# A two-layer graph network: who scales the normalized nodes, and in what order the work between the layers stands

## The edit

The x1 scaling moves from VectorE (`tensor_scalar`) to ScalarE (`activation` with scale and bias), ahead of that chunk's placement. VectorE makes all one-hots and works chunk 0 ahead of the index chain; TensorE places chunk 0 between the first two products of that chain. Three waits on earlier sums stand in the gathers. Two transposes use other PSUM banks. SyncE reads the windows of groups 0 to 3 between the stores of xw, each behind the stores that it needs; the first four stores count on semaphores of their own. The memset and the picks and keys of groups 0 and 1 stand ahead of the wait for the last placement.

```diff
@@ -277,7 +277,7 @@
         VALS = MANY + GK
         VG = GK * SL * NV
         vals_of = lambda s: s_ps[:, s, VALS:VALS + SB // 2 * VG]
-        rel_banks = [z_ps[:, 0, :], z_ps[:, 1, :], m1_ps[:, 0, :]]
+        rel_banks = [t_ps[:, 1, :], s_ps[:, 1, :], t_ps[:, 0, :]]
 
         lasts_v = lambda c: s_ps[:, c % 2, 0:CH * (TA + 1)].rearrange("p (h k) -> p h k", k=TA + 1)
         end_ps, in_col_ps, col_full_ps = s_ps[:, 1, 0:H], s_ps[:, 0, 0:H], s_ps[:, 0, H:2 * H]
@@ -427,9 +427,12 @@
             for s in range(UN):
                 pool.wait_ge(run_st[s], 16 * IT)
             pool.wait_ge(vals_ps, G)
-            for h in range(H):
-                pool.indirect_dma_start(rows[:, h, :], None, seg_tab[:, :],
-                                        IOA(ap=end_i[:, h:h + 1], axis=0)).then_inc(seg_ld[chunk_of[h]], 16)
+            for c, cols in enumerate(norm_cols):
+                if c >= 2 and c % 2 == 0:
+                    pool.wait_ge(x1_sum, c - 1)
+                for h in range(cols.start, cols.stop):
+                    pool.indirect_dma_start(rows[:, h, :], None, seg_tab[:, :],
+                                            IOA(ap=end_i[:, h:h + 1], axis=0)).then_inc(seg_ld[c], 16)
 
             pool.wait_ge(fat_zero, 1)
 
@@ -523,12 +526,21 @@
             sp.wait_ge(rel_st, 32)
             for r in range(UN):
                 rows1(r)
-            for b in range(HX // GT):
+            def xw_store(b):
                 sp.wait_ge((xw_even, xw_odd)[b % 2], b // 2 + 1)
-                sp.dma_start(xw_tab.rearrange("(h p) d -> p h d", p=P)[:, b * GT:(b + 1) * GT, :], xw[:, b * GT:(b + 1) * GT, :]).then_inc(xw_st, 16)
-            sp.wait_ge(xw_st, 16 * (HX // GT))
+                sp.dma_start(xw_tab.rearrange("(h p) d -> p h d", p=P)[:, b * GT:(b + 1) * GT, :], xw[:, b * GT:(b + 1) * GT, :]
+                             ).then_inc(x_ld[b] if b < UN else xw_st, 16)
+
+            for b in range(UN):
+                xw_store(b)
             for g in range(UN):
+                for b in range(UN + 2 * g, UN + 2 * g + 2):
+                    xw_store(b)
+                sp.wait_ge(x_ld[g], 32)
                 windows(xw_tab, g)
+            for b in range(3 * UN, HX // GT):
+                xw_store(b)
+            sp.wait_ge(xw_st, 16 * (HX // GT - UN))
             for g in range(UN, G):
                 sp.wait_ge(fat_ps, GK * (g - UN + 1))
                 sp.sem_inc(sp_waited, 1)
@@ -674,13 +686,15 @@
                 cols = norm_cols[c]
                 nc.scalar.activation(std[:, cols], mv[:, cols, 1], ACT.Sqrt, bias=eps[:]).then_inc(std_done, 1)
 
-            roots(0, 0)
-            for c in range(NC):
+            for c, cols in enumerate(norm_cols):
+                roots(0, c)
+                act.wait_ge(rstd_done, c + 1)
+                for h in range(cols.start, cols.stop):
+                    last = nc.scalar.activation(x1[:, h, :], x1_sums[:, h, :], ACT.Identity, bias=shift_by[:, h:h + 1], scale=rstd[:, h:h + 1])
+                last.then_inc(x1_done, 1)
                 for b in range(NB):
                     if chunk_of[batch(b)[-1]] == c:
                         place(1, b)
-                if c + 1 < NC:
-                    roots(0, c + 1)
 
             for b in range(0, HX // GT, 2):
                 act.wait_ge(xw_ps, b + 1)
@@ -1058,6 +1072,21 @@
             V.tensor_scalar(lots[:], many[:], ROUND, ROUND, ALU.add, ALU.subtract).then_inc(lots_done, 1)
             dve.wait_ge(lots_done, 1)
             one_hots(range(min(H, hot_late)))
+            for k in range(UN):
+                dve.wait_ge(run_st[k], 16 * IT)
+            one_hots(range(hot_late, H))
+
+            def x1_chunk(c):
+                cols = norm_cols[c]
+                dve.wait_ge(seg_ld[c], 16 * NORM[c])
+                for h in range(cols.start, cols.stop):
+                    last = V.scalar_tensor_tensor(x1_sums[:, h, :], rows[:, h, :], full[:, h:h + 1], x_sb[:, h, :], ALU.mult, ALU.add)
+                last.then_inc(x1_sum, 1)
+                dve.wait_ge(x1_sum, c + 1)
+                moments(c, x1_sums[:, cols, :])
+                scales(0, c)
+
+            x1_chunk(0)
             dve.wait_ge(firsts_ps, 1)
             V.tensor_copy(firsts[:], firsts_bank)
             link(V.tensor_scalar(moved[:], firsts_bank[0:NBK], -1.0, float(FR), ALU.mult, ALU.add))
@@ -1093,21 +1122,8 @@
                 dve.wait_ge(rel_ps, k + 1)
                 n = min(GE, -(-SL * K // P) * P - k * GE)
                 V.tensor_copy(rel_rows[:, k * GE:k * GE + n], bank[:, 0:n]).then_inc(rel_rows_done, 1)
-            for k in range(UN):
-                dve.wait_ge(run_st[k], 16 * IT)
-            one_hots(range(hot_late, H))
-            for c, cols in enumerate(norm_cols):
-                dve.wait_ge(seg_ld[c], 16 * NORM[c])
-                for h in range(cols.start, cols.stop):
-                    last = V.scalar_tensor_tensor(x1_sums[:, h, :], rows[:, h, :], full[:, h:h + 1], x_sb[:, h, :], ALU.mult, ALU.add)
-                last.then_inc(x1_sum, 1)
-                dve.wait_ge(x1_sum, c + 1)
-                moments(c, x1_sums[:, cols, :])
-                scales(0, c)
-                dve.wait_ge(rstd_done, c + 1)
-                for h in range(cols.start, cols.stop):
-                    last = V.tensor_scalar(x1[:, h, :], x1_sums[:, h, :], rstd[:, h:h + 1], shift_by[:, h:h + 1], ALU.mult, ALU.add)
-                last.then_inc(x1_done, 1)
+            for c in range(1, NC):
+                x1_chunk(c)
 
 
             def picks(i, r):
@@ -1144,16 +1160,25 @@
                 cols = norm_cols[c]
                 V.tensor_tensor(acc[:, cols, :], acc[:, cols, :], bl_bc[:, :].unsqueeze(1).to_broadcast([P, NORM[c], D]), ALU.add).then_inc(res_done, 1)
 
+            dve.wait_ge(x1_done, NC)
+            V.memset(fat[:, :, SL * KW:], 0.0).then_inc(fat_zero, 1)
+            for r in range(2):
+                picks(0, r)
+                keys(0, r)
             dve.wait_ge(placed, 2 * H)
             dve.wait_ge(late_ld, 32)
-            V.memset(fat[:, :, SL * KW:], 0.0).then_inc(fat_zero, 1)
+            for r in range(2):
+                later_blocks(0, r)
             for b in range(1, HX // GT, 2):
                 dve.wait_ge(xw_ps, b + 1)
                 V.tensor_copy(xw[:, b * GT:(b + 1) * GT, :], by_block(place_ps[b % len(place_ps)])).then_inc(xw_odd, 1)
             for r in range(UN):
-                step1(0, r)
+                if r >= 2:
+                    step1(0, r)
                 bias_added(r)
-            dve.wait_ge(xw_st, 16 * (HX // GT))
+            dve.wait_ge(xw_st, 16 * (HX // GT - UN))
+            for b in range(UN):
+                dve.wait_ge(x_ld[b], 32)
             for c in range(CH):
                 V.tensor_scalar(node_row[:, c * CN:(c + 1) * CN], iota_n[:], float(c * CN), None, ALU.add).then_inc(rows_numbered, 1)
             with dve.Fori(1, IT) as i:
@@ -1411,6 +1436,13 @@
 
             pe.wait_ge(lots_done, 1)
             mm(firsts_bank, lhsT=after_w[:], rhs=lots[:], start=True, stop=True).then_inc(firsts_ps, 1)
+            def placed_of(c):
+                pe.wait_ge(x1_done, c + 1)
+                for b in range(NB):
+                    if chunk_of[batch(b)[-1]] == c:
+                        place(1, b)
+
+            placed_of(0)
             pe.wait_ge(sums_done, 1)
             mm(begin_bank, lhsT=after[0:NBK, 0:NBK], rhs=total[:, K - 1:K], start=True, stop=True).then_inc(begin_ps, 1)
             pe.wait_ge(moved_done, 1)
@@ -1421,15 +1453,15 @@
 
             pe.wait_ge(rel_split, 1)
             for k, bank in enumerate(rel_banks):
+                if k == 2:
+                    pe.wait_ge(pairs_done, 1)
                 for a in range(k * GE, min((k + 1) * GE, SL * K), P):
                     n = min(P, SL * K - a)
                     last = nc.tensor.transpose(bank[0:n, a - k * GE:a - k * GE + P], rel_f[:, a:a + n], ident[:])
                 last.then_inc(rel_ps, 1)
 
-            pe.wait_ge(rel_rows_done, len(rel_banks))
-            for b in range(NB):
-                pe.wait_ge(x1_done, chunk_of[batch(b)[-1]] + 1)
-                place(1, b)
+            for c in range(1, NC):
+                placed_of(c)
             pe.wait_ge(placed, 2 * H)
             for b in range(HX // GT):
                 if b >= len(place_ps):
```

## The program it belongs to

```python
h = x @ W1 + b1
e = concatenate([h[dst], h[src] - h[dst]], axis=-1)
m = relu(relu(e @ W2 + b2) @ W3 + b3)
x = layernorm(x + relu(segment_max(m, dst)))
AX = segment_sum(edge_weight[:, None] * x[dst], src)
out = layernorm(x + einsum('nd,od->no', AX, W) + b)
```

## The kernel as it stood

| what | value |
|---|---|
| median of 3 runs | 2231.81 us (2230.67 to 2232.26) |
| profiled execution, own time / span of its trace | 2234.59 us / 2232.8 us |
| busy over the span: TensorE, VectorE, GpSimd, ScalarE | 82%, 72%, 58%, 38% |
| first of the 49 gathers begins | 1145.69 us |
| index chain on VectorE, firsts to rel_rows | 1152.23 to 1166.39 us |
| sums of chunk 0 / chunk 1 begin | 1168.98 / 1176.36 us |
| product with W begins (all columns placed) | 1230.12 us |
| last block of xw copied | 1244.61 us |
| first message matmuls of layer 1 begin | 1251.97 us |

### Profiler output for the unedited kernel

One profiled execution on the slowest core, in us unless ns is written; L12 is line 12 of the kernel. 1 busy time (PEld: TensorE's weight loads), 2 busy tenths in 40 slices (PEclk: granted clock), 3 DMA queues, 4 the chain that ended last, 5 costly groups with the idle time before them and its releaser, 6 DMA issues.

```text
span 2232.8 us, 62039 instructions
## 1 busy us (share of the span) xinstructions
PE 1823.6 (82%) x15568; PEld 1634.7 (73%) x15568; DVE 1615.4 (72%) x4450; ACT 839.2 (38%) x2385; POOL 1287.5 (58%) x1300
## 2 busy tenths in 40 slices
PE   7868888778887878877854799999999997989884
PEld 7856666666666666666633799999999997888884
DVE  4677888887888888888887555555555556888887
ACT  1623333333333333333312466666666661000003
POOL 6377777777777777777756266666666661000000
PEclk9889999999999999999965899999999999999997
DMA  4466666666666666666631578788878887888884
GB/s 127 132 169 176 186 177 181 178 174 176 178 179 179 176 180 177 179 179 173 182 77 40 181 249 256 249 254 255 252 248 260 259 246 251 262 263 270 261 270 155
DMA packets 534341, 447.34 MB, mean 200 GB/s; under 512 B 64731, under 2 KB 499383, under 8 KB 534240
## 3 DMA queue, kind: packets, MB, share of 16 engines
q1 hardware_dynamic: 342788, 208.10, 33.9%
q0 software_dynamic: 53312, 138.17, 19.7%
q10 hardware_dynamic: 138140, 100.06, 14.8%
HBM read 300.43 MB, written 145.64 MB: 200 GB/s over the span
## 4 chain that ended last, share of the span: by engine, by line
POOL 35%; PE 25%; issue 16%; SPq 13%; DVE 4%; DMA 3%; DVEq 2%; ACT 2%; ACTq 1%; POOLq 0%
POOL whole L424 33%; SPq L495 8%; PE z_ps L1461 5%; PE m_ps L1485 5%; PE t_ps L1461 4%; PE z_ps L1485 4%; PE t_ps L1485 3%; SPq L484 2%; POOL whole L431 2%; SPq L491 2%; DMA win<-xw_tab 1%; DVEq L1182 1%; ACT whole L743 1%; DVE whole L1171 1%; PE t_ps L1241 1%
## 5 line engine op out<-in xcount | busy, mean ns | idle before, releaser
L424 POOL DMA_INDIRECT whole<-q_tab,src_ti x784 | 778.2, 993 | 270.4 <-issue 237.7
L441 POOL DMA_INDIRECT tab<-whole,row_at x392 | 396.8, 1012 | 244.6 <-issue 133.1
L1373 PE MATMUL m_ps<-ident,whole 128*128 128x128 f32 x1568 | 324.0, 289 | 201.5 <-DMA whole<-q_tab,src_ti 173.9
L1120 DVE TENSOR_SCALAR whole<-row_bc,node_id 128x768 f32<-128x768 uint8 x392 | 235.0, 642 | 276.2 <-DMA row_bc<-rel_tab 220.6
L1373 PEld LDWEIGHTS m_ps<-ident,whole 128*128 128x128 f32 x1568 | 240.4, 194 | 243.7 <-DMA whole<-q_tab,src_ti 138.1
L1461 PE MATMUL z_ps<-win,whole 128*128 128x128 f32 x2352 | 291.4, 281 | 32.0 <-DMA win<-xw_tab 18.1
L1374 PE MATMUL m_ps<-oh,win 128*128 128x128 f32 x1568 | 307.0, 278 | 0.0
L636 ACT ACTIVATE m<-m_ps,bias 128x512 f32<-128x512 f32 x196 | 134.7, 687 | 455.8 <-PE m_ps L1374 454.2
L1461 PEld LDWEIGHTS z_ps<-win,whole 128*128 128x128 f32 x2352 | 274.5, 194 | 35.3 <-issue 24.8
L1461 PE MATMUL t_ps<-win,whole 128*128 128x128 f32 x2352 | 286.4, 278 | 8.6 <-issue 6.2
L1171 DVE TENSOR_TENSOR whole<-whole 128x384 f32<-128x384 f32 x440 | 246.8, 561 | 52.8 <-issue 38.4
(11 more groups left out here) (277 smaller groups left out, 3064.7 us busy)
## 6 DMA issues: line engine op xcount, KB each, us to landing
win<-p_tab SPq DMA_DIRECT2D x784, 64.0 KB
seg_tab<-run_e ACTq DMA_DIRECT2D x196, 256.0 KB
win<-xw_tab SPq DMA_DIRECT2D x784, 64.0 KB
whole<-tab SPq DMA_DIRECT2D x220, 200.0 KB
whole<-tab ACTq DMA_DIRECT2D x220, 200.0 KB
row_bc<-seg_row_tab SPq DMA_DIRECT2D x196, 128.0 KB
row_bc<-rel_tab SPq DMA_DIRECT2D x196, 96.0 KB
whole<-q_tab,src_ti POOLq DMA_INDIRECT x784
```

Of the source, the lines that this page charges most:

```text
L424: pool.indirect_dma_start(qg[:, g % RING, j, :], None, q_tab[:, :], IOA(ap=src_ti[:, t:t + 1], axis=0)).then_inc(q_ld[g % RING], 16)
L441: pool.indirect_dma_start(tab[:, :], IOA(ap=row_at[0:FR, k:k + 1], axis=0), fat[0:FR, k % RR, :], None).then_inc(fat_st[k % RR], 16)
L1120: last = V.tensor_scalar(pick[:, s, j, :], row_bc[:, r, 0:GK * SLOTS], node_id[:, j:j + 1], None, ALU.is_equal)
L1373: mm(m1_ps[:, s, c], lhsT=qg[:, r % RING, j, :], rhs=ident[:], start=True, stop=False)
```

## Forecast, written ahead of the run

Gathers were taken to set the pace between the layers. The last placement loses 1 us, but the fifth group starts near 1263 instead of 1267.39, and the later loop keeps 4 to 5 us: 2227 us, 8 in 10 between 2221 and 2233.

## Timing with the edit

Run time stayed within half a per cent, up by 0.20%.

The changed kernel takes 2237.73 us (median of 29 runs, 2231.28 to 2245.77); the kernel before, measured beside it, takes 2233.08 us (29 runs, 2227.66 to 2238.32). The ratio is 1.0020 with a 95% interval of 1.0011 to 1.0029: the change makes the kernel slower, by about 4.6 us. The profiled execution of the changed kernel took 2235.40 us, its span is 2233.6 us.

A forecast was written before the change was run, and what follows sets the result against it.

The forecast's parts named there:

- the scaling would cost ScalarE about what it cost VectorE: Scaling of x1 between the layers: about 2.2 us for eight columns on ScalarE, against 2.14 us on VectorE.
- it had 51 us (six times 8.5): Between the layers: six chunks at ScalarE's pace, 2.2 + 5.5 + 0.85 = 8.5 us each, last placement near 1231.
- GpSimd's gathers would still set the pace: Between the layers: some 10 us of gathers a chunk, above ScalarE's 8.5 us for scaling and placing.
- the index chain would come 3.79 us later behind chunk 0's placement: Between the layers: the chain waits for chunk 0's matmuls, 3.79 us, so chunk 1 starts near 1180 instead of 1176.
- the first message group would start early: Behind the placement: with window reads between the stores, the first message group can start at 1246 instead of 1252.
- some of this gain is kept: Later loop: keeps a shift of 4 to 5 us, the 1 us lost at the last placement already in it.
- the fifth group was to start on TensorE after 32.0 us: Loop behind the product: fifth group starts near 1263, against 1267.39 before, after the numbering of rows.
- it was foretold for 23.5 us behind the product: SyncE's queue: the last xw store is issued at about 1254.5 and lands near 1257.5.
- The way to a slower time that the prediction named: ScalarE between the layers: over 10 us a chunk, last placement slips 8 us, ending at 2236 us; slower overall had chance 0.15.

## Afterwards

### Why the prediction was wrong

The prediction said 2227 us, a gain of 5 us; the kernel took 2237.73 us against 2233.08. The main cause of the 4.6 us lost is the scaling of x1 on ScalarE instead of VectorE. With that part alone put back on VectorE the changed kernel took 2228.47 us, 0.9989 of the kernel before (0.9973 to 1.0005), instead of 1.0020 (1.0011 to 1.0029); the two intervals don't meet. The product with W began 83.4 us after the first gather instead of 88.9. Added alone to the kernel before, with VectorE's last loop at the same place in its program as in the changed kernel, the time was 1.0011 (1.0000 to 1.0022) of the kernel before. That this is the scaling, and not the place of that last loop (VectorE's program is 49 instructions longer with the scaling in it), rests on the traces: the last phase was no shorter in the longer programs.

- That the scaling would cost ScalarE about what it cost VectorE was wrong, and this is the step that failed: a term of the sum was mis-sized. The prediction put 2.2 us for eight columns; they took 3.19 us, 0.40 us each, so that a chunk took 9.25 us on ScalarE and not 8.5. From the sums of chunk 1 to the product with W, six chunks, it had 51 us (six times 8.5); they took 54.5 us (1179.31 to 1233.84), and 50.1 us with the scaling back on VectorE. Counted from the first gather, the product began 3.5 us later than foretold.
- That GpSimd's gathers would still set the pace, at some 10 us a chunk, was wrong with it. In the changed kernel no chunk after the first waited for its gather, and three waited 4.3 to 4.4 us each for ScalarE's square root. The square root of the next chunk is queued behind scaling and placing of this one, and the placing holds ScalarE idle for 2.24 us until TensorE's first four columns are there. The parts are in series, not side by side. They were so in the kernel before, at 8.2 to 8.7 us a chunk; a longer scaling had nowhere to hide.
- That the index chain would come 3.79 us later behind chunk 0's placement was right (3.77 us measured), and chunk 1 began at 1179.31, near the 1180 foretold. From the kernel with the scaling alone moved to the changed one the product slips by 2.1 us more, which is put down to this chain; with the scaling on VectorE the later chain delayed nothing.
- That the first message group would start early was right: 1249.13 us against 1251.97, though foretold for 1246, most of the difference being the late product. That some of this gain is kept was right as well, but it was put too high. Behind the begin of the product, the fifth group was to start on TensorE after 32.0 us (1231 to 1263), against 37.3 us in the kernel before; it started after 33.8 us in the changed kernel and after 33.2 us in the kernel before with the new order of stores and window reads alone. So the gain was 3.5 us and not 5.3. The last xw store stands behind all 16 window reads; it was foretold for 23.5 us behind the product and issued 25.0 us behind it (1258.80). The fifth group's window reads wait for that store to land and came no earlier than before (29.2 us against 28.5 us).
- In the sum, the fifth group was foretold to start 117.3 us after the first gather, against 121.7 us before, and started after 122.7 us: 3.5 us of the miss are the late product, 1.8 us the smaller gain behind it. That is 1 us lost, and at the first read of pairs the two traces are level. Where the rest of the 4.6 us between the medians arises, the single traces can't say.
- The way to a slower time that the prediction named, ScalarE falling behind so far that the last placement slips and eats the gain, is what happened, at 9.25 us a chunk and not at the 10 us and more it thought necessary. Its 2236 us, near the 2237.73 measured, came from a slip of 8 us with the full gain behind it; the slip was 4.4 us, so the nearness is luck.

The Trainium skill, on its page "ScalarE: Activation LUTs", in the section "What ACT_TABLE_LOAD costs", gives 186 ns + 0.833 ns per element for an ACTIVATE, 93 ns more for each operand that is one value per partition, and an overlap of 93 ns between neighbours. By that page the scaling, with bias and scale both such operands and 128 elements, would be estimated at 479 ns for one and 386 ns from one to the next; the trace agrees, with 482 ns and 0.40 us. The placing copies, which have neither operand, took 278 ns each.

Open is what the new order on SyncE is worth by itself: with it the kernel before took 0.9991 (0.9978 to 1.0005), which is no measured difference. The traces speak for a gain: the first read of pairs came 623.5 to 624.4 us behind the product in the three kernels with the new order, and 626.1 to 629.8 us behind it in the five with the old one. The three waits in the gathers were not tried alone; in the trace of the changed kernel no gather behind the first had more than 0.31 us of idle time before it, so they held nothing up there.

### What to carry to other kernels

Before work is moved to an idle engine, price it on that engine with its operands (0.40 us against 0.27 us a column here), and add it to the loop of dependences it enters, not to that engine's busy share: ScalarE was busy 38% of the span and still set the pace there. Judge an early start by where the work is done: here the fifth group's reads were issued no earlier and its matmuls still began 3.5 us earlier, and only a mark further on, such as the first read of a later phase, tells what is kept. And when an experiment far from a loop changes that loop's time, compare the position of its code before believing the edit.

### What the runs showed of the hardware that was not expected

The same loop code on VectorE ran differently by where it lay in the program. Beginning at instruction 1169 in two kernels, its turns had 2.83 to 2.91 us, mostly 2.87, from one comparison to the next across the loop's end; at 1171, 1218 and 1220, in six kernels, 2.75 to 2.81 us in nearly all turns. In both kernels at 1169 the clock granted to TensorE fell to 1.2 GHz behind the pause again and again, six and seven times and mostly in every third turn, while in the others it fell once in this loop or not at all; such a turn took 16.8 us instead of 15.4, and the reads of pairs 8.5 and 12.3 us more (347.5 and 349.6 us against 339.0 and 337.3 with two more instructions ahead of the loop). The medians went from 2246.70 to 2240.08 us and from 2245.97 to 2235.87 us. That the position sets this is shown by the two pairs of kernels, though the longer of each pair ran later and on another chip; that it is the 0.1 us more of pause that lets the clock fall is only argued, from their coming together, and why the position lengthens the pause no view shows.
